# A gated cross-attention block on one core: another order in the opening, roots on ACT, three orderings in later steps

## The chip, the cores and the metric

The kernel runs on one core of one Trainium2 chip. The metric is the device time of one execution in microseconds. The core's engines run beside each other and each takes its own instructions in order: TensorE (PE: products and turns, PEld: weight loads), VectorE (DVE), ScalarE (ACT), GpSimd (POOL), and SyncE (SP), which only issues transfers here. They meet at semaphores.

## The reference, cut to what matters

x has 2 x 1024 tokens of 256, the context 2 x 77 rows of 256. Everything is float32.

```python
# normalised x attends to the normalised context and one null key (16 heads of 64)
xn = layer_norm(layernorm(x), ln_in_g, ln_in_b)
cn = layer_norm(context, ln_ctx_g, ln_ctx_b)
q, (k, v) = xn @ Wq, split(cn @ Wkv)
q, k = l2_normalize(q) * q_scale, l2_normalize(concat(k, null_k)) * k_scale
attn = softmax(q @ k.T * 8)                   # per head, 78 keys
out = layer_norm(concat(attn @ v) @ Wo, ln_out_g, ln_out_b)
x = x + tanh(g_xattn) * out
# feed-forward with a mask of active units, up to three passes
h = relu(layernorm(x) @ Wm.T)                 # first pass: 1024 units
ffn = h @ Wp.T                                # more passes only if the new mask is novel enough
x = x + tanh(g_ffn) * ffn
```

## The kernel before, in words

The 2048 tokens are 16 tiles of 128 rows (TILES), eight for each batch. A product of two float32 numbers is made of three products of a high and a low part (`three`), so most operands exist twice: ACT writes the high part (xnh, Wqh, ph, hh) and VectorE or POOL the low part, which is the number less its high part (xnl on POOL, Wql, pl and hl on VectorE).

The program is five lists written by hand, one for each engine. Nothing is scheduled: each engine takes its list in order, and a wait at the head of a list holds all that stands behind it.

*Opening* (steps before tile 0). SP loads the context, the first four tiles of x, single rows of parameters (L494 to L498), then whole weights: keys' half of Wkv, Wq, values' half of Wkv, more of x, and so on. VectorE takes mean and variance of the context and makes its inverse root with `rsqrt` (L39), a guess from the bits and three Newton steps, eleven operations that each wait for the one before. ACT normalises the context (`context`, cz), TensorE turns it, ACT scales it (`context_turned`, cT), and TensorE makes the keys (`keys`), turns two groups of x (`turn_x`), makes the values and then the queries of tiles 0 to 3. Ahead of each of the first waits TensorE runs turns of the identity that nobody reads (`keep_busy`). On VectorE `xn_whole(c)` reads a turned group of x, scaled, from which ACT makes xnh and POOL xnl (`xn_low`); `key_sums` sums the squares of the keys.

*Steps t = 0 to 15.* In step t TensorE makes the scores of tile t, turns the probabilities of tile t - 1 (`turn_probs`) and multiplies them by the values times Wo (`attend`). VectorE scales the scores into E, ACT takes exponentials (`exps`), VectorE sums them and takes the reciprocal (`sum_exps`, L1113), POOL multiplies E by it (`normalise`, L573). In steps 1, 3 and 5 a later group of x is turned as well (TURN), in steps 1, 6 and 9 the norms of the queries of four tiles are made (NORMS: a maximum on VectorE, Ln and Exp on ACT, a Newton step). POOL's list in a step is: the low part of a turned group if there is one, then `normalise(t)`, then the attention of tile t - 2 added to x. From step 9 on hidden tiles of the feed-forward fill TensorE between: `hidden_tile(n)` needs the low parts up to tile n - 2 (`hidden_low`).

*End.* After step 15 the last norms, the last hidden tiles and projections, and a search that decides whether more passes are needed. POOL splits w_c2 for it into high and low part (w_split: three casts, L642, three subtractions, L644).

Of the kernel before, what the change touches and what calls it, by code (L numbers as in the profile page):

```python
# [7 lines left out]
I32 = mybir.dt.int32  # L8
ALU = mybir.AluOpType
# [3 lines left out]
P = 128  # L13
HEADS, HD = 16, 64
SCALE = 8.0
LN_EPS = 1e-5
NORM_EPS = 1e-12
R = 0.7
RSQRT_GUESS = float(0x5F3759DF)
# [17 lines left out]


def rsqrt(dve, do, y, v, t):  # L39

    yi = y.bitcast(I32)
    do(dve.tensor_scalar(yi, v.bitcast(I32), 1, None, ALU.arith_shift_right))
    do(dve.tensor_scalar(yi, yi, -1.0, RSQRT_GUESS, ALU.mult, ALU.add))
    for _ in range(3):
        do(dve.tensor_tensor(t, y, y, ALU.mult))
        do(dve.scalar_tensor_tensor(t, t, -0.5, v, ALU.mult, ALU.mult))
        do(dve.scalar_tensor_tensor(y, t, 1.5, y, ALU.add, ALU.mult))


def flamingo_block(nc, x, ctx_in, g_xattn, g_ffn, Wq, Wkv, Wo, null_kv, q_scale, k_scale,  # L50
# [34 lines left out]
    with es:  # L85
# [185 lines left out]
        def later(name, shape, dt=F32):  # L271
# [31 lines left out]
        gate_in, wq_in, wk_in, wv_in, wo_in, wqT_in, ctx_dma, par_in, nullk_in, wm_in, wc_in = map(  # L303
            sem, ("gate_in", "wq_in", "wk_in", "wv_in", "wo_in", "wqT_in", "ctx_dma", "par_in", "nullk_in", "wm_in",
                  "wc_in"))
        y_out = [sem(f"y_out{c}") for c in range(CH)]
        y_last = sem("y_last")
# [6 lines left out]
        nbc_ready = sem("nbc_ready")  # L314
        nbx_ready, z_ready, z_more, pe_xT, xn_full, xn_hi, xn_lo = map(
# [38 lines left out]
        VBK = (4, 7, 5)  # L354
# [132 lines left out]
        def _(sp):  # L487
# [4 lines left out]
            sp.dma_start(cx[:, :, :], ctx_in.rearrange("b j d -> j b d")).then_inc(ctx_dma, 16)  # L492
            x_load(0)
            for s in range(2):  # L494
                half = slice(HD * s, HD * s + HD)
                sp.dma_start(rows[4:5, half], q_scale.rearrange("(o n) -> o n", o=1)).then_inc(par_in, 16)
                sp.dma_start(rows[5:6, half], k_scale.rearrange("(o n) -> o n", o=1)).then_inc(par_in, 16)
                sp.dma_start(rows[6:7, half], null_kv[1:2, :]).then_inc(par_in, 16)  # L498
            wkv_v = Wkv.rearrange("(k p) n -> p k n", p=P)
            sp.dma_start(Wkv_s[:, :, 0:INNER], wkv_v[:, :, 0:INNER]).then_inc(wk_in, 16)  # L500
# [52 lines left out]
        def _(pool):  # L553
# [62 lines left out]
            pool.wait_ge(tanh_done, 1)  # L616
            pool.wait_ge(out_in, 16 * 2)
# [8 lines left out]
            for t in range(TILES):  # L626
                if t in (6, 7):
                    wm_low(t - 6)
# [34 lines left out]
        def _(act):  # L663
# [211 lines left out]
            for n in range(3):  # L875
                a_high(n)
# [1027 lines left out]
```

## Time and profile before

| | us |
|---|---|
| median of 3 runs | 334.1 (333.52 to 334.35) |
| the profiled execution | 334.73 |
| its span, first to last instruction | 332.9 |
| busy: TensorE, its weight loads | 322.4, 285.7 |
| busy: VectorE, ACT, POOL | 225.2, 162.8, 120.6 |

The page says that TensorE is busy nearly all the time. Its products are pipelined, and their ends are modelled: the start of one and of the next tell its pace. In a row of the timeline, equal instructions that follow each other are merged (x8); a bracket at its end says how long the engine had been idle, and what released it.

### The profile page before, as it was taken

The page shows a single profiled execution, that of the slowest core. Times are in us where ns is not written, and L with a number is a line of the kernel's source. Part 1 is how long each engine was busy: PE and PEld are TensorE (multiplying, and loading weights), DVE is VectorE, ACT ScalarE, POOL GpSimd, SP SyncE. Part 2 cuts the span into 40 slices and gives each one's busy share as a digit, 9 for nine tenths or more (in the row PEclk, how much of TensorE's full clock was granted, in tenths as well). Part 3 has the DMA queues.
Part 4 walks back from the last instruction along what each step waited for, and adds up shares of the span by engine and source line. Part 5 has one row for each costly group of instructions (what it writes and reads, how often), then busy time and mean ns, then how long its engine had stood idle before and what let it go on. Part 6 is the DMA issues. An engine that isn't in the chain of part 4 may idle for free.

```text
span 332.9 us, 5093 instructions
## 1 busy us (share of the span) xinstructions
PE 322.4 (97%) x1900; PEld 285.7 (86%) x1900; DVE 225.2 (68%) x533; ACT 162.8 (49%) x334; POOL 120.6 (36%) x122
## 2 busy tenths in 40 slices
PE   6999999999999999999998999999999999999994
PEld 6478898789889898999887899998889998789994
DVE  4679986456758877887696865578675765543680
ACT  3688764435363556564754644325455325542411
POOL 4460013004413652776326643250440525900121
PEclk9999999999999999999999999999999999999999
DMA  5991000070000000000000000000000029000011
GB/s 157 396 339 61 1 2 0 0 253 1 2 0 1 2 0 2 1 1 2 0 1 2 0 0 2 0 2 0 1 2 1 2 71 243 3 0 2 0 66 66
DMA packets 10003, 14.02 MB, mean 42 GB/s; under 512 B 1243, under 2 KB 8825, under 8 KB 9849
## 3 DMA queue, kind: packets, MB, share of 16 engines
q1 hardware_dynamic: 9617, 13.66, 12.8%
q8 instruction: 16, 0.26, 0.3%
q14 instruction: 10, 0.08, 0.1%
q10 hardware_dynamic: 296, 0.01, 0.0%
q0 software_dynamic: 64, 0.01, 0.0%
HBM read 11.58 MB, written 2.10 MB: 41 GB/s over the span
## 4 chain that ended last, share of the span: by engine, by line
PE 73%; DVE 14%; ACT 6%; issue 2%; POOL 2%; DMA 2%; SPq 1%; POOLq 0%; DVEq 0%; ACTq 0%
PE ps L1415 16%; PE ps L1417 15%; PE ps L1416 15%; PE ps L1578 9%; PE ps L1600 5%; PE ps L1580 5%; PE ps L1549 3%; PE ps L1531 2%; DMA rows<-in_L_xattn_null_kv_dram 2%; DVE small L1080 1%; DVE small L1057 1%; DVE pl L1159 1%; PE ps L1767 1%; ACT ck L981 1%; DVE small L1115 1%
## 5 line engine op out<-in xcount | busy, mean ns | idle before, releaser
L576 POOL TENSOR_TENSOR E<-E,small 128x1248 f32<-128x1248 f32 x16 | 36.4, 2277 | 84.9 <-DVE small L1117 84.9
L1578 PE MATMUL ps<-VW,ph 128*128 128x512 f32 x160 | 58.7, 403 | 0.0
L818 ACT ACTIVATE ph<-ps 128x512 fp32r<-128x512 f32 (+1 forms) x48 | 23.6, 526 | 61.4 <-PE ps L1600 61.4
L1580 PE MATMUL ps<-VW,pl 128*128 128x256 f32 x160 | 44.9, 281 | 0.0
L1159 DVE TENSOR_TENSOR pl<-ps,ph 128x512 fp32r<-128x512 f32 (+1 forms) x48 | 27.4, 598 | 20.9 <-ACT ph L818 20.9
L1578 PEld LDWEIGHTS ps<-VW,ph 128*128 128x128 f32 x160 | 30.0, 188 | 6.9 <-issue 0.2
L1415 PE MATMUL ps<-Ah,xnh 128*128 128x390 f32 (+1 forms) x96 | 33.9, 353 | 0.0
L1416 PE MATMUL ps<-Al,xnh 128*128 128x390 f32 (+1 forms) x96 | 33.8, 352 | 0.0
L1417 PE MATMUL ps<-Ah,xnl 128*128 128x390 f32 (+1 forms) x96 | 33.8, 352 | 0.0
L1108 DVE TENSOR_TENSOR E<-ps,small 128x390 f32<-128x390 f32 (+1 forms) x48 | 27.1, 586 | 6.7 <-PE ps L1417 6.0
L570 POOL TENSOR_TENSOR xnl<-xf,xnh 128x512 fp32r<-128x512 f32 x8 | 10.3, 1284 | 56.8 <-ACT xnh L754 56.8
L1580 PEld LDWEIGHTS ps<-VW,pl 128*128 128x128 f32 x160 | 30.3, 189 | 0.3
L1415 PE MATMUL ps<-Wph,hh_a 128*128 128x256 f32 x96 | 27.7, 289 | 0.0
L1416 PE MATMUL ps<-Wpl,hh_a 128*128 128x256 f32 x96 | 27.1, 283 | 0.0
L1417 PE MATMUL ps<-Wph,hl_a 128*128 128x256 f32 x96 | 27.1, 283 | 0.0
L1212 DVE SCALAR_TENSOR_TENSOR hl_a<-ps,hh_a 128x512 fp32r<-128x512 f32 x24 | 16.3, 679 | 15.9 <-ACT hh_a L841 15.9
L1415 PE MATMUL ps<-Wqh,xnh 128*128 128x512 f32 x64 | 26.8, 418 | 0.1
L1417 PE MATMUL ps<-Wqh,xnl 128*128 128x512 f32 x64 | 25.2, 393 | 0.0
L1416 PE MATMUL ps<-Wql,xnh 128*128 128x512 f32 x64 | 25.0, 391 | 0.0
L1115 DVE TENSOR_REDUCE small<-E 128x16 f32<-128x1248 f32 x16 | 23.1, 1447 | 0.4 <-ACT E L785 0.4
L841 ACT ACTIVATE hh_a<-ps 128x512 fp32r<-128x512 f32 x24 | 14.3, 597 | 18.3 <-PE ps L1417 18.3
L1600 PE MATMUL ps<-ident,E 128*128 128x128 f32 x160 | 22.7, 272 | 0.4 <-POOL E L576 0.4
(201 smaller groups left out, 795.4 us busy)
## 6 DMA issues: line engine op xcount, KB each, us to landing
resid<-in_x_dram SPq DMA_DIRECT2D x4, 512.0 KB, 8.4
Wkv_s<-in_L_xattn_Wkv_dram SPq DMA_DIRECT2D x2, 1024.0 KB, 8.9
w_c<-in_L_ffn_Wc_dram SPq DMA_DIRECT2D x2, 768.0 KB, 7.5
out_dram<-yo SPq DMA_DIRECT2D x3, 512.0 KB, 9.0
wq_raw<-in_L_xattn_Wq_dram SPq DMA_DIRECT2D x1, 1024.0 KB, 9.0
wqT<-in_L_xattn_WqT_dram SPq DMA_DIRECT2D x1, 1024.0 KB, 13.9
Wo_s<-in_L_xattn_Wo_dram SPq DMA_DIRECT2D x1, 1024.0 KB, 17.2
wp_raw<-in_L_ffn_Wp_dram SPq DMA_DIRECT2D x1, 1024.0 KB, 5.9
```

The costliest lines, as they stand in the source:

```text
L576: pool.tensor_tensor(E[:, t % 2, 0:PACK].rearrange("p (h j) -> p h j", h=HEADS), E[:, t % 2, 0:PACK].rearrange("p (h j) -> p h j", h=HEADS ...
L818: act.activation(ph[:, k0:k1, :], ps[:, BT[n % 2], 0:P * (k1 - k0)].rearrange("p (m t) -> p m t", t=P), ACT.Copy).then_inc(p_hi, 1)
L1108: dve.tensor_tensor(E[:, t % 2, KEYS * h0:KEYS * (h0 + n)].rearrange("p (h j) -> p h j", h=n), ps[:, BS[g], 0:KEYS * n].rearrange("p (h j) ...
L1115: do(dve.tensor_reduce(den[:, t % 2, :], E[:, t % 2, 0:PACK].rearrange("p (h j) -> p h j", h=HEADS), AX.X, ALU.add))
L1159: dve.tensor_tensor(pl[:, k0:k1, :], ps[:, BT[n % 2], 0:P * (k1 - k0)].rearrange("p (m t) -> p m t", t=P), ph[:, k0:k1, :].bitcast(F32), A ...
L1212: dve.scalar_tensor_tensor(hl[f][:, j, :], ps[:, hidden_bank(n), :], 0.0, hh[f][:, j, :].bitcast(F32), ALU.max, ALU.subtract).then_inc(h_l ...
L1415: pe.matmul(dst, lh, rh, start=first, stop=False)
L1416: pe.matmul(dst, lh, rl, start=False, stop=False)
L1417: return pe.matmul(dst, ll, rh, start=False, stop=last)
L1578: pe.matmul(ps[:, BV, :], ph[:, m, :], VW[b][:, m, :, :].rearrange("p a c -> p (a c)"), start=m == 0, stop=False)
L1580: mm = pe.matmul(ps[:, BV, 0:D], pl[:, m, :], VWh[b][:, m, :], start=False, stop=m == KT - 1)
L1600: mm = pe.transpose(ps[:, BT[n % 2], P * (m - k0):P * (m - k0) + P], E[:, s % 2, P * m:P * m + P], ident[:, :])
```

## The change

1. SP: the doubled rows of parameters come as three transfers instead of six, and ahead of x; the keys' half of Wkv comes in two halves, one ahead of x and one behind. ACT issues the rows of the norms' parameters ahead of the gates.
2. `rsqrt` is gone. VectorE's variance goes to ACT, which takes Ln and Exp, and VectorE makes one Newton step: for the context, for the first tiles of x and for the others.
3. One of the two instructions of cz and of cT moves from ACT to VectorE, the second of cT with a bank of its own.
4. TensorE runs 30 turns of the identity instead of 44, and both batches' keys ahead of the turns of x; the values use other banks.
5. ACT: tanh of the gates moves from the start to step 0, between the squares of tile 6 and the exponentials of tile 0; POOL's scaling of G and TB by it moves into step 1. In the opening ACT's copies of the keys come between other work.
6. VectorE: in step 1 `sum_exps` stands ahead of the turned x and the norms, in step 9 one `hidden_low` ahead of `sum_exps`.
7. POOL waits for ACT's last z of the feed-forward (`zf_ready`) before it splits w_c2.

```diff
-            for s in range(2):
-                half = slice(HD * s, HD * s + HD)
-                sp.dma_start(rows[4:5, half], q_scale.rearrange("(o n) -> o n", o=1)).then_inc(par_in, 16)
...
+            for a, src in twice:
+                sp.dma_start(rows[a:a + 1, 0:P].rearrange("o (s n) -> o s n", s=2),
+                             src.unsqueeze(1).to_broadcast([1, 2, HD])).then_inc(par_in, 16)
...
+            sp.dma_start(Wkv_s[:, :, 0:512], wkv_v[:, :, 0:512]).then_inc(wk_in[0], 16)
             x_load(0)
...
+            sp.dma_start(Wkv_s[:, :, 512:INNER], wkv_v[:, :, 512:INNER]).then_inc(wk_in[1], 16)
...
             for t in range(TILES):
+                if t == 1:
+                    gated_parameters()
...
+            pool.wait_ge(zf_ready, CT * CH)
             pool.wait_ge(wc_in, 16 * 4)
...
+            def tanh_of_gates():
+                act.wait_ge(gate_in, 16 * 2)
+                act.activation(tg, gates, ACT.Tanh).then_inc(tanh_done, 1)
+                act.preload_act_table_set("natural_log_exp_and_others")
+
+            def root_guess(n, y, v, tt):
+                act.wait_ge(lv_ready, n + 1)
+                act.activation(tt, v, ACT.Ln).then_inc(act_chain, 1)
+                chain[0] += 1
+                act.wait_ge(act_chain, chain[0])
+                act.activation(y, tt, ACT.Exp, scale=-0.5).then_inc(lr_guess, 1)
...
             context_turned()
-            first_z(0)
+            keys(0, (0,))
+            first_norm()
+            first_z(0, 0, 2)
+            keys(0, (1,))
+            first_z(0, 2, 4)
+            squared_keys(0)
             wq_high(0)
             xn_high(0)
             wq_high(1)
-            keys(0)
-            squared_keys(0)
-            xn_high(1)
             keys(1)
             squared_keys(1)
             values(0)
             key_norms()
+            xn_high(1)
...
             squares(6)
+            tanh_of_gates()
             exps(0)
...
+            def refine(n, y, v, tt):
+                dve.wait_ge(lr_guess, n + 1)
+                do(dve.tensor_tensor(tt, y, y, ALU.mult))
+                do(dve.scalar_tensor_tensor(tt, tt, -0.5, v, ALU.mult, ALU.mult))
+                do(dve.scalar_tensor_tensor(y, tt, 1.5, y, ALU.add, ALU.mult))
...
+                if t == 1:
+                    sum_exps(t)
                 if t in TURN:
                     xn_whole(TURN[t])
...
+                if t == 9:
+                    hidden_low(n + 1)
+                if t != 1:
+                    sum_exps(t)
...
-            keep_busy(36)
+            keep_busy(26)
             turn_parameters()
-            keep_busy(4)
+            keep_busy(2)
             context_turn()
-            keep_busy(4)
+            keep_busy(2)
             keys(0)
+            keys(1)
             turn_x(0)
-            keys(1)
             turn_x(1)
```

VectorE in the opening, before, behind the first turn of x (xf is the turned x, ksq the squares of the keys, kn the keys, sq_a the squares of the queries of tile 0):

```order
L1075 TENSOR_SCALAR xf<-ps,small 128x256 x2
L1240 TENSOR_TENSOR Wql<-wq_raw,Wqh 128x1024 x2
L1075 TENSOR_SCALAR xf<-ps,small 128x256 x2
L1180 TENSOR_REDUCE small<-ksq 78x16 x2
L1184 TENSOR_SCALAR small<-small 78x32
L1188 TENSOR_TENSOR small<-small 78x32
```

and after:

```order
L1108 TENSOR_SCALAR xf<-ps,small 128x256 x2
L1213 TENSOR_REDUCE small<-ksq 78x16
L1274 TENSOR_TENSOR Wql<-wq_raw,Wqh 128x1024 x2
L1213 TENSOR_REDUCE small<-ksq 78x16
L1217 TENSOR_SCALAR small<-small 78x32
L1108 TENSOR_SCALAR xf<-ps,small 128x256 x2
```

The first batch's sum of squares has moved ahead of the low parts of Wq, the second turned group of x behind both sums.

POOL around steps 0 and 1, before (E is what it normalises, xnl_72 the low part of group 5 of x, G and TB the output norm's parameters):

```order
L619 TENSOR_SCALAR G<-G,small 128x256
L620 TENSOR_SCALAR TB<-TB,small 128x256
L623 MEMSET E 128x2x32
L570 TENSOR_TENSOR xnl_70<-xf,xnh_69 128x512
L576 TENSOR_TENSOR E<-E,small 128x1248
L570 TENSOR_TENSOR xnl_72<-xf,xnh_71 128x512
L576 TENSOR_TENSOR E<-E,small 128x1248 x2
```

and after:

```order
L608 MEMSET E 128x2x32
L561 TENSOR_TENSOR xnl_70<-xf,xnh_69 128x512
L567 TENSOR_TENSOR E<-E,small 128x1248
L615 TENSOR_SCALAR G<-G,small 128x256
L616 TENSOR_SCALAR TB<-TB,small 128x256
L561 TENSOR_TENSOR xnl_72<-xf,xnh_71 128x512
L567 TENSOR_TENSOR E<-E,small 128x1248 x2
```

The two scalings have moved behind the first normalising; the low part of group 5 stands between the normalising of tile 0 and that of tile 1 in both.

VectorE at the end of step 9, before (hl_a is the low part of a hidden tile, E the exponentials, ob the attention's output):

```order
L1097 SCALAR_TENSOR_TENSOR small<-small 128x64
L1115 TENSOR_REDUCE small<-E 128x16
L1117 RECIPROCAL small<-small 128x16
L1212 SCALAR_TENSOR_TENSOR hl_a<-ps,hh_a 128x512
L1134 TENSOR_TENSOR ob<-ps,ob 128x256
```

and after:

```order
L1130 SCALAR_TENSOR_TENSOR small<-small 128x64
L1245 SCALAR_TENSOR_TENSOR hl_a<-ps,hh_a 128x512
L1148 TENSOR_REDUCE small<-E 128x16
L1150 RECIPROCAL small<-small 128x16
L1167 TENSOR_TENSOR ob<-ps,ob 128x256
```

The low part of hidden tile 1 has moved ahead of the sum and its reciprocal.

## Rows read from the trace of the kernel before

**Rows 1.** The page, its first table: busy us (share) xinstructions

```profile
PE 322.4 (97%) x1900; PEld 285.7 (86%) x1900; DVE 225.2 (68%) x533; ACT 162.8 (49%) x334; POOL 120.6 (36%) x122
```

**Rows 2.** Timeline, opening: start us, us, engine, line, operation, out<-in, count, idle before

```profile
5.51 0.17 DVE L1031 TENSOR_SCALAR small<-small 77x2 f32<-77x2 f32 x1
...
7.85 0.16 DVE L1033 SCALAR_TENSOR_TENSOR small<-small 77x2 f32<-77x2 f32 x1
...
8.04 1.09 ACT L686 ACTIVATE cz<-cx,small 77x256 f32<-77x256 f32 x2 [0.38 <-DVE small L1033]
...
9.78 0.85 ACT L693 ACTIVATE cT<-ps,small 128x154 f32<-128x154 f32 x2 [0.64 <-PE ps L1477]
...
10.68 3.66 PE L1486 MATMUL ps<-Wkv_s,cT 128*77 128x512 f32 x8 [0.57 <-ACT cT L693]
...
17.24 1.27 POOL L570 TENSOR_TENSOR xnl<-xf,xnh 128x512 fp32r<-128x512 f32 x1
...
17.53 2.05 DVE L1240 TENSOR_TENSOR Wql<-wq_raw,Wqh 128x1024 fp32r<-128x1024 f32 x1 [0.31 <-ACT Wqh L698]
...
20.41 1.20 DVE L1180 TENSOR_REDUCE small<-ksq 78x16 f32<-78x1024 f32 x1
...
23.18 0.50 PE L1415 MATMUL ps<-Wqh,xnh 128*128 128x512 f32 x1
...
25.04 0.23 ACT L716 ACTIVATE small<-small 78x32 f32<-78x32 f32 x1
```

**Rows 3.** The keys' weights (line 500), issue at 3.56: us to landing

```profile
DMA to landing us min/median/max: 6.8/6.8/6.8
```

**Rows 4.** Timeline, a table load in the opening, and step 0

```profile
6.38 1.28 ACT L671 ACT_TABLE_LOAD   x1
...
73.26 1.25 ACT L785 ACTIVATE E<-E 128x1248 f32<-128x1248 f32 x1 [3.00 <-DVE E L1108]
...
76.43 2.28 POOL L576 TENSOR_TENSOR E<-E,small 128x1248 f32<-128x1248 f32 x1
...
79.52 1.04 PE L1600 MATMUL ps<-ident,E 128*128 128x128 f32 x8
```

**Rows 5.** Timeline, step 1

```profile
84.38 0.99 DVE L1075 TENSOR_SCALAR xf<-ps,small 128x256 f32<-128x256 f32 x2
...
86.71 1.29 POOL L570 TENSOR_TENSOR xnl<-xf,xnh 128x512 fp32r<-128x512 f32 x1 [8.00 <-ACT xnh L754]
86.74 1.45 DVE L1115 TENSOR_REDUCE small<-E 128x16 f32<-128x1248 f32 x1
...
88.56 2.27 POOL L576 TENSOR_TENSOR E<-E,small 128x1248 f32<-128x1248 f32 x1 [0.56 <-DVE small L1117]
...
90.88 1.09 PE L1600 MATMUL ps<-ident,E 128*128 128x128 f32 x8 [0.39 <-POOL E L576]
```

**Rows 6.** Timeline, step 9

```profile
177.32 0.63 DVE L1212 SCALAR_TENSOR_TENSOR hl_a<-ps,hh_a 128x512 fp32r<-128x512 f32 x1
...
178.00 0.50 PE L1415 MATMUL ps<-xch_a,Wmh 128*128 128x512 f32 x1 [0.84 <-DVE hl_a L1212]
```

**Rows 7.** Timeline, behind step 15

```profile
280.76 3.28 POOL L642 CAST w_split<-w_c 128x1024 fp32r<-128x1024 f32 x3 [2.77 <-DMA w_c<-in_L_ffn_Wc_dram]
...
282.04 0.89 DVE L1149 SCALAR_TENSOR_TENSOR small<-small 128x1 f32<-128x1 f32 x1
...
283.16 0.60 ACT L830 ACTIVATE z<-resid,small 128x256 f32<-128x256 f32 x1 [2.49 <-DVE small L1150]
...
283.81 1.09 PE L1615 MATMUL ps<-ident,z 128*128 128x128 f32 x8 [0.37 <-ACT z L830]
...
285.11 0.50 PE L1415 MATMUL ps<-xch_a,Wmh 128*128 128x512 f32 x1 [0.21 <-DVE hl_b L1212]
```

**Rows 8.** Half microseconds of the opening: busy us and instructions by engine, granted clock, DMA

```profile
2.50:3.00 0.50, 0.50 (x4) 0.50 (x3) 0.00 (x0) 0.00 (x0) 0.50 (x2) 1.00 0.34 95
...
6.00:6.50 0.50, 0.50 (x7) 0.50 (x6) 0.40 (x4) 0.32 (x2) 0.00 (x0) 1.00 1.45 337
```

More of the change, by code:

```diff
@@ L36, in do @@
         self.eng.wait_ge(self.sem, self.n)
[L39 to L47, printed above, removed]
 def flamingo_block(nc, x, ctx_in, g_xattn, g_ffn, Wq, Wkv, Wo, null_kv, q_scale, k_scale,
@@ L684, in context @@
                 act.wait_ge(nbc_ready, 1)
-                for b in range(B):
-                    act.activation(cz[:, b, :], cx[:, b, :], ACT.Identity, scale=rs_all[0:J, b:b + 1],
-                                   bias=nb_all[0:J, b:b + 1]).then_inc(cz_ready, 1)
+                act.activation(cz[:, 0, :], cx[:, 0, :], ACT.Identity, scale=rs_all[0:J, 0:1],
+                               bias=nb_all[0:J, 0:1]).then_inc(cz_ready, 1)
             def context_turned():
@@ L691, in context_turned @@
                 act.wait_ge(pe_czT, 1)
-                for k in range(DK):
-                    act.activation(cT[:, k, :], ps[:, 5, B * J * k:B * J * k + B * J], ACT.Identity,
-                                   scale=cx_gb[:, 0, k:k + 1], bias=cx_gb[:, 1, k:k + 1]).then_inc(cT_ready, 1)
+                act.activation(cT[:, 0, :], ps[:, 5, 0:B * J], ACT.Identity,
+                               scale=cx_gb[:, 0, 0:1], bias=cx_gb[:, 1, 0:1]).then_inc(cT_ready, 1)
             def wq_high(k):
@@ L698, in wq_high, with keys @@
                 act.activation(Wqh[:, k, :], wq_raw[:, k, :], ACT.Copy).then_inc(wq_hi, 1)
-            def keys(b):
-                for n in range(2):
+            def keys(b, halves=(0, 1)):
+                for n in halves:
                     act.wait_ge(pe_k, 2 * b + n + 1)
@@ L876, in _ @@
                 a_high(n)
+            later_norm()
             first_z(1, 0, 2)
@@ L1232, in _ @@
             context_norm()
-            first_stats(0, 2)
             parameters()
-            first_stats(2, CT)
+            context_turned()
+            first_stats(0, CT)
             first_norm()
             xn_whole(0)
+            key_sums(0)
             for h in range(DK):
@@ L1241, in _ @@
                                   ALU.subtract).then_inc(wq_lo, 1)
+            key_sums(1)
             xn_whole(1)
-            key_sums(0)
-            key_sums(1)
             scale_keys()
@@ L1310, in _ @@
                     query_norms(NORMS[t])
-                sum_exps(t)
+                if t == 9:
+                    hidden_low(n + 1)
+                if t != 1:
+                    sum_exps(t)
                 if y is not None:
                     add_ffn(y)
-                if n is not None:
+                if n is not None and t != 9:
                     hidden_low(n + 1)
```

80 lines of the change are left out of this document (47 added, 33 removed).

## The prediction

> **What bounds the kernel now.** I read the page's table of engines first: TensorE is busy 97% of the span [rows 1], so a change is worth what it takes from TensorE's path, and what it adds there. The view of waits then gives TensorE's few stops, and the timeline around each shows what ended it: the opening up to the first product of the queries, one stop in step 1, one in step 9, two near 284 us. Behind the opening TensorE is the pace of all engines, so an offset won there is carried to the end as long as no other engine becomes late. Each part of the change lies at one of these places.
>
> **Opening, up to the keys.** The context's chain is: variance on VectorE, eleven small operations for the root, normalising on ACT, turn on TensorE, scale on ACT, first product of the keys at 10.68 [rows 2]. (1) From the variance at 5.51 to the shift at 7.85 pass 2.34; the shift hands over at 8.04. Now the variance (0.17) goes to ACT for Ln and Exp (0.23 each by the key norms' row [rows 2], 0.55 with both handovers), then three small operations of 0.2: the shift starts at 5.51 + 0.2 + 0.55 + 0.6 = about 6.8 instead of 7.85: 1.05 earlier. (2) Normalising takes 1.09 for two instructions; VectorE does one of them beside ACT: 0.5 less. (3) The scale takes 0.85 for two: 0.4 less. Sum 1.95: the keys may start at 8.7. The table that ACT needs is loaded ahead, since tanh's table no longer comes first. The parameters' rows now stand before x in SP's queue, as three DMAs where there were six; their turn no longer lies behind x's half megabyte.
> The keys' weights: the whole megabyte was issued at 3.56 and landed 6.8 later, 10.4 [rows 3]. In halves around x the same bytes stand ahead of the second half, so it lands at about 10.2 to 10.4; the first half goes before x and has its time. The keys of one batch fill 3.45 (3.66 in [rows 2] with the drain of the last product), so the second half is wanted 1.7 after the first, at 10.4: no wait, or a few tenths. x lands later by its half megabyte, which is hidden: x is turned only behind both keys now, at 8.7 + 6.9 = 15.6.
>
> **Opening, behind the keys.** All TensorE work from first key product to first query product fills at most 23.18 - 10.68 = 12.5 [rows 2], so by its own work TensorE would reach the queries at 21.2, 2.0 earlier. But the turn of x has moved behind the second keys, and VectorE's order behind it is now xn_whole(0), key_sums(0), the two low parts of Wq, and the queries wait for both. From the turn's end at about 16.3: 0.99, then 1.20 for the sums [rows 2] gives 18.5. About then POOL runs xn_low(0): it follows xf (17.3) and ACT's xnh, some 0.8 later by an estimate, and with its 1.27 [rows 2] lasts from 18.1 to 19.4. Before, the second low part started at 17.53 beside that operation, which ended at 18.51, and ended 1.07 after it: it was held as long as POOL ran. So I put the first low part's end at 19.4 + 1.07 = 20.5 and the second's at 21.7. The queries start at 21.7: 1.5 earlier, not 2.0. Behind it ACT and VectorE are about as tight (key_sums(1) and xn_whole(1) come after the low parts, and ACT's values and squares wait for them); I take off 0.3, bounded by 0 and by one key_sums, 1.2. The later root of the other x tiles loses eight small operations on VectorE's path, which helps to keep the 1.2. Term: **-1.2**, bounds -2.0 and 0.
>
> **Idle turns.** Fourteen fewer turns stand ahead of waits, so they take nothing from the sum; what they are for is a question of the clock (rivals).
>
> **Tanh in step 0.** Two table loads of 1.28 and 0.2 of tanh, 2.8 in all, are put ahead of the exponentials of step 0, where ACT sat idle 3.00 [rows 4]. Cost 0; if it took longer, POOL's normalising ends at 78.71 and TensorE wants it at 79.52, so the first 0.8 over are free [rows 4]. The trace bounds the load from below at its 1.28. The Trainium skill, "ScalarE: Activation LUTs", section "What ACT_TABLE_LOAD costs", adds a drain of about 1.38 to each load of 1.28; by that the switch costs 5.5, 2.5 over the gap, and TensorE would lose 2.5 - 0.8 = 1.7. What the trace shows speaks against it: behind the second load, which ends at 7.66, ACT starts at 8.04 [rows 2, 4].
>
> **Step 1.** The sum of the exponentials moves ahead of xn_whole(5), and the two scalings of G and TB stand on POOL behind the first normalising. The scalings are hidden: POOL waits from 78.71 [rows 4] to 86.71 [rows 5]. The sum and its reciprocal hold VectorE 1.7 (from 86.74 to just ahead of 88.56 [rows 5]). POOL's order is not changed: xn_low(5) still stands ahead of normalising tile 1, and it needs xn_whole(5), the maximum, Ln, Exp and xnh, a chain that ran from 84.38 to 88.00 [rows 5]. Started 1.7 later it ends at 89.7. Normalising tile 1 starts there instead of at 88.56, and TensorE, which already stops for it (0.39 in [rows 5]), goes on 1.1 later. VectorE gains the early sum, but the one who reads it stands in line behind the operation that was put back. Term: **+1.1**, bounds -0.5 (the whole stop goes) and +1.7.
>
> **Step 9.** The low part of hidden tile 1 moves ahead of the sum. TensorE waited 0.84 for it, until 178.00; it ran at 177.32 behind the sum and can run some 1.5 earlier, by the sum's duration [rows 5, 6]. Then nothing is late: the sum ends 0.65 later, and normalising has over a microsecond until TensorE has done the next scores. Term: **-0.9**, bounds -1.0 and -0.5.
>
> **POOL's wait near the end.** It looks like an ordering wait. But the three casts of w_split (3.28 from 280.76) ran beside the small operations of the last norm: one took 0.89 where its kind takes 0.16, and ended as the second of the casts did, at 282.9 [rows 2, 7]. ACT's last z waited for them until 283.16, TensorE for z until 283.81, and then again at 285.11 for a low part that ACT could only start behind z [rows 7]. Now the casts wait for that very z, so the chain is 0.7 shorter by that row, and up to 1.0 if another of its four was held too. The brackets of the two stops, 0.37 and 0.21, count from the modelled end of the product before; counted from its start and the pace of the products they cost 0.5 and 0.4. POOL starts the casts when z ends, about 283.1 instead of 280.76, and w_split is ready 2.3 later; what reads it is the search behind the last products, which I take for cover enough without a row. Term: **-0.9**, bounds -1.0 and 0.
>
> **Sum.** -1.2 + 1.1 - 0.9 - 0.9 = -1.9. The profiled execution took 334.73, its span 332.9 and 1.8 around it; that is 0.6 above the median of the runs, 334.1. From the execution 332.8, on the median's scale **332.2 us**. About 1.0 us (0.3%) is what a measurement of this kernel can tell from no change.
>
> **Rivals.**
> A. Step 1 does what its move looks like: POOL gets the sum early and TensorE's stop there goes, -0.5 instead of +1.1: 330.6. For it: the sum is what ended POOL's wait before [rows 5]. Against: the order of POOL, above.
> B. The opening brings nothing: the second half of the weights lands late, or the low parts of Wq and what follows absorb all. 334.1 - 0.7 = 333.4. For it: 10.4 landed against 10.4 needed, with the memory queue full.
> C. The switch of tables costs more than the row of a load: 332.2 + 1.7 = 333.9. Against it: the 8.04 above.
> D. The clock, the case that ends slower. Early turns came 4 in half a microsecond, later ones 7, while the row of the granted clock reads 1.00 in both [rows 8]: nearly twice the pace, the step between 1.2 and 2.4 GHz, which came in the course of the turns. With ten turns fewer in front TensorE stands idle longer ahead of the keys. If it falls back there, the keys and values run at half pace: a stretch of T at the low level costs T/2. If it lasts into the second batch's keys, 3.2, it costs 1.6: 333.8. It ends slower than before by more than 1.0 from T = 5.8 on; through both keys at the low level, 6.9, 3.45 are lost: 335.7. Against: TensorE stands idle 0.57 ahead of the keys today, and they run at 3.66/8 = 0.46 a product all the same [rows 2]; at the low level a product would take 0.9. The Trainium skill, "TensorE: Matmul & The Clock Gate", Part 1, says that activity releases the throttle and idleness brings it back; that speaks against taking turns away, and would give this rival's time.
>
> **How the numbers follow.** Forecast 58%, A 11%, B 15%, C 7%, D 9%. The forecast's own range is 331.2 to 333.2 (bounds of the opening and of the end stage). Range 330.7 to 333.8: it takes in B, part of A and C, and leaves out D's worse half and A with a full opening. Faster by over 0.3% means below 333.1: most of the forecast (0.54), all of A, a quarter of B: 0.69. Slower, above 335.1: D's worse half and little else, 0.06. Same: 0.25.
>
> **What would show it.** The first key product at about 8.7 with no wait on weights; the first query product at about 21.7, waiting on the second low part of Wq, whose first one lies under xn_low(0). In step 1, TensorE's stop ahead of the turned probabilities grows from 0.4 to about 1.5, released by POOL, and POOL by ACT's xnh. In step 9 no stop for the low part; near 282 (shifted) the small operations at 0.16 each and no stops before the last turn. Wrong if the keys start after 10, if the step 1 stop shrinks, if exponentials of step 0 start late behind a table load, or if keys take over 0.43 a piece.

## The result: 333.14 us, 1.1 less than before, where 1.9 less was forecast

The changed kernel took 333.14 us (median of 7 runs, 333.12 to 333.65), the kernel before 334.27 beside it; the ratio is 0.9972, with a 95% interval of 0.996 to 0.9984. That is faster, clear of noise, and inside the range given. But the medians lie 1.1 us apart, and the ratio is worth 0.28%, or 0.9 us: about half of the 1.9 (0.57%) that was forecast, from 334.1 to 332.2. The profiled execution took 333.65, its span 331.9, 1.0 less than the span of before.

The page's first table hardly moves. It shows the same TensorE share, as [rows 1]:

```profile
PE 321.3 (97%) x1886; PEld 284.8 (86%) x1886; DVE 224.2 (68%) x511; ACT 164.5 (50%) x339; POOL 121.2 (37%) x122
```

So the difference has to be read where it arises. The start of the same product in the two timelines gives a ledger. How much later a product starts is called its offset; what the offset gains or loses from one row to the next is what that stretch cost or brought:

| TensorE's product | before | after | offset | this stretch | forecast |
|---|---|---|---|---|---|
| first product of the queries | 23.18 | 23.17 | -0.01 | 0.0 | -1.5 |
| turned probabilities of tile 0 | 79.52 | 79.41 | -0.11 | -0.1 | +0.3 |
| of tile 1 | 90.88 | 91.80 | +0.92 | +1.0 | +1.1 |
| of tile 8, last part | 171.91 | 172.83 | +0.92 | 0.0 | 0 |
| of tile 9 | 182.93 | 182.69 | -0.24 | -1.2 | -0.9 |
| of tile 10 | 196.47 | 196.71 | +0.24 | +0.5 | 0 |
| of tile 15 | 263.22 | 263.47 | +0.25 | 0.0 | 0 |
| first product of the search | 293.58 | 292.77 | -0.81 | -1.1 | -0.9 |

Two stretches differ from the forecast: the opening, and step 10. The view of waits of the changed kernel (who waits, for whom: us in total, times, longest) names what TensorE now stops for:

```profile
PE ps L1524 <- DMA Wkv_s<-in_L_xattn_Wkv_dram: 2.1, 2, 1.3
...
PE ps L1453 <- DVE xf L1108: 1.3, 1, 1.3
PE ps L1453 <- DVE Wql L1274: 0.9, 1, 0.9
...
PE ps L1453 <- DVE hl_a L1245: 0.2, 1, 0.2
```

The two stops for weights and the one for Wql lie in the opening, the one for xf in step 1, the one for hl_a in step 10.

**The opening.** Timeline of the changed kernel, SP's issues, TensorE and VectorE, which answers to [rows 2, 3]:

```profile
1.21 0.69 SPq L486 DMA_DIRECT2D rows<-in_L_xattn_q_scale_dram  x1
...
3.14 0.42 SPq L489 DMA_DIRECT2D Wkv_s<-in_L_xattn_Wkv_dram  x1
3.60 0.46 SPq L480 DMA_DIRECT2D resid<-in_x_dram  x1
4.11 0.51 SPq L491 DMA_DIRECT2D Wkv_s<-in_L_xattn_Wkv_dram  x1
...
9.08 1.91 PE L1524 MATMUL ps<-Wkv_s,cT 128*77 128x512 f32 x4 [1.30 <-DMA Wkv_s<-in_L_xattn_Wkv_dram]
...
11.79 5.38 PE L1524 MATMUL ps<-Wkv_s,cT 128*77 128x512 f32 x12 [0.80 <-DMA Wkv_s<-in_L_xattn_Wkv_dram]
...
17.71 1.00 DVE L1108 TENSOR_SCALAR xf<-ps,small 128x256 f32<-128x256 f32 x2 [3.99 <-PE ps L1473]
18.62 1.20 DVE L1213 TENSOR_REDUCE small<-ksq 78x16 f32<-78x1024 f32 x1
19.86 3.16 DVE L1274 TENSOR_TENSOR Wql<-wq_raw,Wqh 128x1024 fp32r<-128x1024 f32 x2
...
23.17 0.47 PE L1453 MATMUL ps<-Wqh,xnh 128*128 128x512 f32 x1 [0.93 <-DVE Wql L1274]
```

Both parts of cT end at 8.14 instead of 10.63: 2.49 earlier, where 1.95 was forecast. The root, the normalising and the scale gave the 1.95. The other 0.55 come from the context itself, which landed 1.5 earlier. Timeline of VectorE, before, then after:

```profile
4.45 0.75 DVE L1028 BATCH_NORM_STATS2 small<-cx 77x6 f32<-77x256 f32 x2 [4.45 <-DMA cx<-in_ctx_dram]
```

```profile
2.92 0.75 DVE L1052 BATCH_NORM_STATS2 small<-cx 77x6 f32<-77x256 f32 x2 [2.92 <-DMA cx<-in_ctx_dram]
...
3.99 1.14 DVE L1055 TENSOR_SCALAR small<-small 77x2 f32<-77x2 f32 x1
```

The variance (L1055) gave 1.0 of it back: it took 1.14 instead of the 0.17 of [rows 2], beside a memset on POOL that ended at 5.11.

But the first half of the weights lands at 9.0, and the second is used from 11.79, where 10.2 to 10.4 was forecast. From there on VectorE's list runs as worked out (xn_whole, the sum, the two low parts of Wq in 3.16), only 1.4 later, and the queries start where they started before. How late the bytes came is seen in what the transfers moved from 2.5 us on, in 40 slices of 0.69 us. First before, then after:

```profile
GB/s 85 26 70 145 241 328 332 363 423 405 411 429 399 411 423 411 401 366 360 344 352 347 349 349 344 350 372 323 333 317 304 331 344 341 235 37 19 0 0 0
```

```profile
GB/s 6 6 5 1 9 188 288 399 390 375 335 408 432 417 387 429 417 417 380 380 349 346 349 350 349 349 349 344 352 346 327 311 310 332 350 291 165 33 0 12
```

Up to 10.1 us that is 1.9 MB before and 1.4 MB after. Before, SP issued x, the first large transfer, ahead of the six rows; bytes came slowly at first, and at over 300 GB/s from 6 us on:

```profile
1.23 0.41 SPq L490 DMA_DIRECT2D resid<-in_x_dram  x1
```

Now the three rows come first, and each takes 0.56 to 0.69 of SP's time where one of the six took 0.25 to 0.36: 1.81 for three against 1.62 for six. The first large transfer is issued at 3.14, 1.9 later; nothing much flows until 6 us, and over 300 GB/s from 7.3 on.

That the rows alone hold it back is not shown. The transfer issued at 3.14 moved next to nothing for 2.4 us more. From 3.5 to 5.5 us the queues moved (packets, MB, share of the DMA engines; by what they carry q1 is SP's queue and q10 ACT's):

```profile
q10 hardware_dynamic: 164, 0.00, 3.7%
...
q1 hardware_dynamic: 4, 0.00, 0.1%
```

ACT's packets are those of the two gates, which the change issues behind the norms' rows, at 2.14 and 2.59 instead of 0.74 and 1.17. So the rows ahead on SP's queue and the gates beside them on ACT's are two possible causes, and no run moves one without the other. (In the kernel before, ACT's queue moved 254 packets from 2.5 to 5.5 us and SP's 0.27 MB beside them, so the gates do not stop a transfer altogether.)

**Step 1.** Timeline of the changed kernel, which answers to [rows 5]:

```profile
84.25 1.44 DVE L1148 TENSOR_REDUCE small<-E 128x16 f32<-128x1248 f32 x1
...
85.89 0.94 DVE L1108 TENSOR_SCALAR xf<-ps,small 128x256 f32<-128x256 f32 x2
...
86.89 0.49 PE L1453 MATMUL ps<-Wqh,xnh 128*128 128x512 f32 x1 [1.32 <-DVE xf L1108]
...
89.46 2.28 POOL L567 TENSOR_TENSOR E<-E,small 128x1248 f32<-128x1248 f32 x1
...
91.80 1.09 PE L1638 MATMUL ps<-ident,E 128*128 128x128 f32 x8
```

TensorE stops 1.32, but at 86.89, for xn_whole(5) itself, and no longer at the turned probabilities, where [rows 5] show 0.39 and the forecast about 1.5. The second half of the queries writes the bank in which group 5 stood turned (`if 1 in halves and i in (8, 10, 12)`, lines 1495 and 1496, waits for xn_full there), so TensorE needs xn_whole(5) directly. POOL's chain ran as forecast behind it: the normalising starts at 89.46 (89.7 forecast) and ends at 91.74, and TensorE, held up earlier, comes to the turned probabilities at 91.80 by its own pace. Without the stop at 86.89 it would have waited here, until about the same time.

**Steps 9 and 10.** After, then before, POOL and VectorE (L595 and L604 are the low parts of Wp on POOL, L1180, L1181 and L1147, L1148 small operations of the norms on VectorE):

```profile
177.17 1.44 DVE L1148 TENSOR_REDUCE small<-E 128x16 f32<-128x1248 f32 x1
...
178.98 2.27 POOL L567 TENSOR_TENSOR E<-E,small 128x1248 f32<-128x1248 f32 x1 [9.56 <-DVE small L1150]
...
183.53 5.61 POOL L595 TENSOR_TENSOR Wpl<-wp_raw,Wph 128x256 fp32r<-128x256 f32 x8
...
187.93 0.53 DVE L1180 TENSOR_TENSOR small<-small 128x2 f32<-128x2 f32 x1
188.50 0.66 DVE L1181 SCALAR_TENSOR_TENSOR small<-small 128x2 f32<-128x2 f32 x1
...
191.80 0.50 PE L1453 MATMUL ps<-xch_a,Wmh 128*128 128x512 f32 x1 [0.19 <-DVE hl_a L1245]
```

```profile
182.05 5.63 POOL L604 TENSOR_TENSOR Wpl<-wp_raw,Wph 128x256 fp32r<-128x256 f32 x8
...
187.85 0.15 DVE L1147 TENSOR_TENSOR small<-small 128x2 f32<-128x2 f32 x1
188.03 0.16 DVE L1148 SCALAR_TENSOR_TENSOR small<-small 128x2 f32<-128x2 f32 x1
```

The stop of step 9 [rows 6] is gone. But the sum of step 9 now ends later, POOL's normalising starts at 178.98 instead of 177.48, and its low parts of Wp run to 189.1 instead of 187.7. VectorE's small operations, which came just behind them before, now stand beside them and take 0.53 and 0.66.

**Behind step 15.** Timeline after, which answers to [rows 7]:

```profile
281.74 0.16 DVE L1181 SCALAR_TENSOR_TENSOR small<-small 128x1 f32<-128x1 f32 x1
...
282.32 0.60 ACT L842 ACTIVATE z<-resid,small 128x256 f32<-128x256 f32 x1 [1.41 <-DVE small L1183]
...
282.99 3.26 POOL L638 CAST w_split<-w_c 128x1024 fp32r<-128x1024 f32 x3 [4.76 <-ACT z L842]
283.54 1.03 PE L1653 MATMUL ps<-ident,z 128*128 128x128 f32 x8
```

The casts stand behind z, the small operations take 0.16, and the last turn has no bracket: TensorE stops for neither z nor hl_b.

### The profile page after: what moved, and what is told of

It reads as the page before. It is cut to its first block, busy times and chain, and to the rows that moved or that the text cites. A ratio compares the mean times of both kernels' runs of the same rounds, so it can differ in the third digit from the quotient of the medians.

```text
span 331.9 us, 5047 instructions
## 1 busy us (share of the span) xinstructions
PE 321.3 (97%) x1886; PEld 284.8 (86%) x1886; DVE 224.2 (68%) x511; ACT 164.5 (50%) x339; POOL 121.2 (37%) x122
## 4 chain that ended last, share of the span: by engine, by line
PE 83%; DVE 10%; DMA 2%; ACT 2%; SPq 1%; issue 1%; POOL 0%; POOLq 0%; DVEq 0%; ACTq 0%
PE ps L1453 18%; PE ps L1455 17%; PE ps L1454 17%; PE ps L1616 10%; PE ps L1618 5%; PE ps L1638 5%; PE ps L1587 3%; DMA Wkv_s<-in_L_xattn_Wkv_dram 2%; PE ps L1569 2%; PE ps L1524 2%; DVE small L1090 1%; PE ps L1653 1%; DVE small L1113 1%; DVE kn L1226 1%; DVE Wql L1274 1%; PE ps L1473 1%
## 5 line engine op out<-in xcount | busy, mean ns | idle before, releaser
L561 POOL TENSOR_TENSOR xnl<-xf,xnh 128x512 fp32r<-128x512 f32 x8 | 11.2, 1394 | 54.8 <-ACT xnh L766 54.8
L1148 DVE TENSOR_REDUCE small<-E 128x16 f32<-128x1248 f32 x16 | 23.1, 1446 | 0.4 <-ACT E L797 0.4
```

The source lines that it names most:

```text
L1148: do(dve.tensor_reduce(den[:, t % 2, :], E[:, t % 2, 0:PACK].rearrange("p (h j) -> p h j", h=HEADS), AX.X, ALU.add))
```

## Experiments

Each is the changed kernel with one edit. Times are medians, set beside the change's 333.14; the kernel before, run again beside each group of them, took 334.1 to 334.3. Since the keys start between 8.99 and 9.36 in executions with the same opening, an edit's own effect is read from the offsets, here counted against the change: by how much the offset grows or shrinks across the stretch that the edit touches.

**The early sum of step 1 taken back** (s1_undone):

```diff
-                if t == 1:
-                    sum_exps(t)
                 if t in TURN:
...
-                if t != 1:
-                    sum_exps(t)
+                sum_exps(t)
```

> The changed kernel with one part taken back: the sum of the exponentials of tile 1 stands again behind the turned group 5 of x and the norms. Theory (POOL's list): POOL meets the low part of group 5 before the normalising of tile 1, so the early sum only made xn_whole(5), and with it POOL, later; in the trace the turned probabilities of tile 1 lie 0.11 ahead of the kernel before at 83.07 and 0.92 behind it at 91.80. Taken back, POOL's normalising of tile 1 starts near 88.5 instead of 89.46, TensorE goes on 1.0 earlier, and the time falls by 0.8 to 1.1, to about 332.1. Rival (the sum ahead helps, and the loss comes from the two scalings of G and TB that went to this step, or from elsewhere): the time stays at 333.1 or rises by some tenths.

332.40, 0.74 less (0.8 to 1.1 was expected); 1.04 by the offsets across step 1. The place of the sum costs what the ledger says. That POOL's list is the reason does not follow: the next run asks for that.

**POOL's list turned round** (s1_pool):

```diff
+                if t == 1:
+                    normalise(t)
                 if t in TURN:
                     xn_low(TURN[t])
-                normalise(t)
+                if t != 1:
+                    normalise(t)
```

> The changed kernel with its early sum of tile 1, and on POOL the normalising of tile 1 now ahead of the low part of group 5. Theory (POOL's list): the sum, ready at 85.9, is now used at once, the normalising runs 86.0 to 88.3, TensorE's stop in step 1 goes altogether, also the 0.39 of the kernel before: 1.4 less than the change, about 331.8. The low part starts at 88.3, when its operand is ready anyway, and its reader is two steps later. Rival (TensorE's stop has another cause than POOL's order): not below the kernel that only takes the early sum back, about 332.1 or more.

333.63: nothing gained. Timeline of this kernel in step 1:

```profile
86.00 2.27 POOL L567 TENSOR_TENSOR E<-E,small 128x1248 f32<-128x1248 f32 x1 [5.71 <-DVE small L1153]
...
86.62 1.70 DVE L1124 TENSOR_SCALAR small<-small 128x64 f32<-128x64 f32 x1
...
86.76 0.50 PE L1456 MATMUL ps<-Wqh,xnh 128*128 128x512 f32 x1 [1.32 <-DVE xf L1111]
```

The normalising does run at 86.00, 3.5 earlier than in the change, and TensorE stops 1.32 for xf all the same. The theory fell: POOL's order alone changes nothing, since xn_whole(5) holds TensorE first, and as long. The same row pair shows the maximum of the norms (L1124) at 1.70, where it takes 0.18 in the change: it stands beside POOL's normalising until that ends at 88.27.

**The sum between the two places** (s1_mid), behind xn_whole(5) and the maximum, ahead of the Newton step:

```diff
-                if t == 1:
-                    sum_exps(t)
                 if t in TURN:
                     xn_whole(TURN[t])
                 if t in NORMS:
                     sums_max(NORMS[t])
+                if t == 1:
+                    sum_exps(t)
                 if t >= 2:
                     inverse_roots(t)
```

> The changed kernel with the sum of tile 1 behind xn_whole(5) and the maximum of the norms, and ahead of the norms' Newton step: between the old place and the new one. The traces of the two kernels with the early sum show what TensorE waits for in step 1: not POOL, but xn_whole(5) itself (1.32, ahead of the second half of the queries), since the turned group 5 stands in the bank that these queries write. Theory: here xn_whole(5) runs as early as before, so that wait does not come, and the sum is ready 0.3 to 0.5 earlier than at its old place, so the 0.39 that TensorE waited for POOL's normalising shrinks: 0.1 to 0.4 below the kernel that only takes the early sum back, 332.0 to 332.3. Rival (POOL's normalising begins when the low part of group 5 ends, not when the sum does, and holds the small operations of the norms): no better than that kernel, 332.4 or a few tenths above.

333.62, 1.2 above s1_undone: the rival, and further than the few tenths that it had. TensorE no longer waits for xf or for E, but the view of waits shows a new stop of 1.5 for the low part of the probabilities, because VectorE is held:

```profile
87.09 1.08 DVE L1128 TENSOR_TENSOR small<-small 128x64 f32<-128x64 f32 x1
...
88.05 2.28 POOL L567 TENSOR_TENSOR E<-E,small 128x1248 f32<-128x1248 f32 x1
...
88.21 2.20 DVE L1129 SCALAR_TENSOR_TENSOR small<-small 128x64 f32<-128x64 f32 x1
```

Two operations that take 0.23 each elsewhere last until POOL's low part and then POOL's normalising end. The sum, a reduction, takes its 1.45 beside POOL's low part of 1.29 in [rows 5]. The Trainium skill, "SBUF — State Buffer", section "Who interferes with whom", says that a VectorE instruction with two inputs in SBUF shares a read port with a GpSimd instruction that reads SBUF, that the later of the two waits for the whole of the other, and that a reduction is spared; these rows agree with all three. The maximum of s1_pool, which reads one tensor, was held as well (1.70).

**Keys from one half of the weights** (one_half). Both halves of the keys are made from the first half of the weights, so the second half of the keys is a copy:

```diff
-                    pe.wait_ge(wk_in[n], 16)
+                    pe.wait_ge(wk_in[0], 16)
...
-                                       Wkv_s[:, k, 512 * n:512 * n + 512], start=k == 0, stop=k == DK - 1)
+                                       Wkv_s[:, k, 0:512], start=k == 0, stop=k == DK - 1)
```

> The changed kernel, in which the keys of both halves are made from the first half of the weights, so that TensorE never waits for the second (the keys' second half is then a copy of the first; every transfer and every instruction stays). Theory (the second half, landing at 11.8 where 10.4 was forecast, is what the opening lacks): the stop of 0.80 ahead of the second group of keys goes, keys end at 16.2 instead of 17.0, VectorE starts xn_whole(0) at 16.9 instead of 17.7 and queries(0) start at 22.2 to 22.5 instead of 23.17; time lower by 0.6 to 0.9. Rival (x's chain, or Wq, is as late as the second half): queries(0) stay at 22.9 to 23.3 and the time at 333.1.

332.48, 0.66 less; 0.64 by the offset at tile 0, carried to the end (0.79 when counted from the start of the keys). Timeline:

```profile
9.23 7.06 PE L1524 MATMUL ps<-Wkv_s,cT 128*77 128x512 f32 x16 [1.45 <-DMA Wkv_s<-in_L_xattn_Wkv_dram]
...
22.58 0.47 PE L1453 MATMUL ps<-Wqh,xnh 128*128 128x512 f32 x1 [1.04 <-DVE Wql L1274]
```

So the stop of 0.80 is worth 0.6 to 0.8, over half of the 1.1 that the opening lacks; the first half is late besides (1.45 here).

**The second half ahead of x** (wk_swap):

```diff
-            x_load(0)
             sp.dma_start(Wkv_s[:, :, 512:INNER], wkv_v[:, :, 512:INNER]).then_inc(wk_in[1], 16)
+            x_load(0)
```

> The changed kernel with two transfers of the opening exchanged: the second half of the keys' weights stands ahead of the first tiles of x. Theory 1 (the second half bounds the opening): it lands 1.0 to 1.7 earlier than now, when TensorE's second group of keys starts at 11.79, and keys run through from 9.08 to about 16.0. x lands by its half megabyte later, 11.7 instead of 10.4; its normalised tiles were ready at 16.3 and would be at about 17.5, and TensorE then waits for those: queries(0) at 23.1 to 23.7, the time 332.9 to 333.7. Theory 2 (the weights alone bound it, x has slack): queries(0) at 22.2, time 332.2.

333.70, 0.56 more, queries at 23.68: theory 1. Keys run through from 9.22, and then TensorE waits for the normalised tiles of x, 0.17 and 0.81 (the view of waits: ACT z, 1.0 in two stops). x has no slack to give.

**Large transfers ahead of the rows** (wk_early): both halves of the weights and then x go first, the rows go to ACT's queue, and the gates are issued later:

```diff
-            for a, src in twice:
-                sp.dma_start(rows[a:a + 1, 0:P].rearrange("o (s n) -> o s n", s=2),
...
+            sp.dma_start(Wkv_s[:, :, 512:INNER], wkv_v[:, :, 512:INNER]).then_inc(wk_in[1], 16)
             x_load(0)
-            sp.dma_start(Wkv_s[:, :, 512:INNER], wkv_v[:, :, 512:INNER]).then_inc(wk_in[1], 16)
...
             for a, src in enumerate((ln_in_g, ln_in_b, ln_ctx_g, ln_ctx_b)):
                 act.dma_start(rows[a:a + 1, :], src.rearrange("(o n) -> o n", o=1)).then_inc(gb_in, 16)
-            act.dma_start(gates[:, 0:1], g_xattn.partition_broadcast(P)).then_inc(gate_in, 16)
+            for a, src in twice:
+                act.dma_start(rows[a:a + 1, 0:P].rearrange("o (s n) -> o s n", s=2),
...
             context_turned()
+            act.dma_start(gates[:, 0:1], g_xattn.partition_broadcast(P)).then_inc(gate_in, 16)
```

> The changed kernel with the three doubled rows of parameters issued on ACT's queue in place of the two gates (which go behind the scaling of the turned context), so that SP issues the keys' weights, both halves, and x right behind the context: at 1.2, 1.7 and 2.1 instead of 3.14, 4.11 and 3.60. Theory (the large transfers started 1.9 late, because the three rows ahead of them took 1.8 of SP's time to issue): the first half lands near 7, the second near 8.5, x near 9; keys start when cT is ready, 8.2 to 8.7, and end near 15.3; Wq and the rest land 1.9 earlier too; queries(0) at 21.3 to 21.9, 1.3 to 1.9 earlier, and the time falls by 1.0 to 1.7, to 331.4 to 332.1. Rival 1 (the rows land later behind the big transfers, as in the kernel before, where TensorE waited for them until 8.51): keys not before 9, gain under 0.6. Rival 2 (what is won ahead of the queries is lost behind them, VectorE being as late): queries(0) earlier, but the products from 40 us on no more than 0.3 earlier, time 332.8 or more.

338.41, 5.3 more: rival 1, and far past it. TensorE's turn of the parameters waits for the rows:

```profile
11.00 0.24 PE L1508 MATMUL ps<-ident,rows 7*128 7x7 f32 x1 [3.73 <-DMA rows<-in_L_xattn_null_kv_dram]
```

Half-kilobyte rows issued beside megabytes are turned at 11.00, in the change at 6.55. Three stretches (length; busy time and instructions of PE, PEld, DVE, ACT, POOL; granted clock; DMA share; GB/s) show the transfers and the clock:

```profile
3.00:3.50 0.50, 0.50 (x5) 0.50 (x4) 0.00 (x0) 0.00 (x0) 0.50 (x1) 1.00 1.08 274
...
11.00:12.00 1.00, 1.00 (x6) 0.98 (x7) 0.39 (x2) 0.00 (x0) 0.00 (x0) 0.50 1.06 426
...
18.00:19.00 1.00, 1.00 (x3) 0.30 (x2) 0.49 (x3) 0.40 (x1) 0.37 (x1) 1.00 0.93 312
```

The large transfers do come early here, 274 GB/s from 3.0 to 3.5 us, where the change moved 9. But the gates are out of the way too: ACT's queue moves 5 packets from 2.5 to 5.5 us, where it moved 173 in the change, and 265 from 12.5 on, when the gates are issued. So this run does not tell the rows from the gates.

And more is lost than the wait: after 3.73 idle the granted clock is 0.50 (1.2 GHz), and it stays there up to 17 us. So what rival D describes does happen, here after a stop of 3.73; the change runs its key products at 1.00 after its stop of 1.30.

**Wq's first parts ahead** (wq_ahead), in the 4 us in which VectorE stood idle ahead of xn_whole(0):

```diff
+            wq_high(0)
             first_z(0, 2, 4)
             squared_keys(0)
-            wq_high(0)
...
-            xn_whole(0)
-            key_sums(0)
-            for h in range(DK):
+            def wq_low(h):
...
+            wq_low(0)
+            xn_whole(0)
+            key_sums(0)
+            wq_low(1)
```

> The changed kernel with one order changed in the opening: ACT makes the first high part of Wq ahead of the third and fourth normalised tile of x, and VectorE the first low part ahead of xn_whole(0), in the 4 us in which it stood idle before 17.71. Theory (behind the keys the queries wait for VectorE's list: xn_whole 1.0, sums 1.2, two low parts 3.16, one after the other up to 23.02): with 1.6 taken out of that list the second low part ends near 21.9, queries(0) start when the values end, at 22.24, 0.9 earlier, the scaled keys are ready 1.1 earlier, and the time falls by 0.6 to 0.9. Rival (TensorE is then held elsewhere in the opening, by the second group's turn or by the keys' norms): queries(0) earlier, but the products at 40 us no more than 0.3 earlier than in the changed kernel.

332.78, 0.36 less (0.6 to 0.9 was expected). The queries start at 22.18, without a stop, 1.19 earlier when counted from the start of the keys; at tile 0 0.61 of it is left. The rest went to a new stop, the turned keys waiting for ACT's values:

```profile
28.58 1.17 PE L1555 MATMUL ps<-ident,kn 78*128 78x78 f32 x12 [0.40 <-ACT VB L738]
```

The bracket counts from the modelled end of the product before. Counted by the starts, as in the ledger, the turned keys take 1.97 up to the next product (27.75 to 29.72) where the change takes 1.41, and these 0.56 are all that is missing.

**Half of Wp's low parts later** (wp_late):

```diff
                     wp_low(0)
-                    wp_low(1)
...
                 normalise(t)
+                if t == 10:
+                    wp_low(1)
                 add_attention(t - 2)
```

> The changed kernel with one piece of POOL's list moved: the second four low parts of Wp behind the normalising of tile 10 instead of ahead of it. Theory (step 10's new loss: the low parts now run until 189.1, because the normalising of tile 9 starts 1.5 later behind the moved sum, and while they run, VectorE's small operations of the norms take 0.53 and 0.66 instead of 0.16, so the sum and the low part of a hidden tile come 1.0 later and TensorE stops at 191.80): the small operations take 0.16 again, the stop goes, and TensorE is 0.4 to 0.5 earlier from step 10 on; time 332.6 to 332.8. Rival (the sum of tile 9 being late is enough by itself): the stop at 191.8 stays, time 333.1.

332.89, 0.25 less (0.3 to 0.5 was expected); 0.47 by the offsets across step 10. POOL's first four low parts are over before the norms, which take 0.16 again, and the stop is gone:

```profile
183.52 2.84 POOL L595 TENSOR_TENSOR Wpl<-wp_raw,Wph 128x256 fp32r<-128x256 f32 x4
...
187.69 0.16 DVE L1182 SCALAR_TENSOR_TENSOR small<-small 128x2 f32<-128x2 f32 x1
```

**Step 9 as before** (s9_undone):

```diff
-                if t == 9:
-                    hidden_low(n + 1)
...
-                if n is not None and t != 9:
+                if n is not None:
                     hidden_low(n + 1)
```

> The changed kernel with the order of step 9 as before (the low part of hidden tile 1 behind the sum). Theory: TensorE stops for it again (0.84 by its bracket, 1.16 by the offsets), but the sum ends 0.65 earlier, POOL's list of steps 9 and 10 runs earlier, its low parts of Wp end before the norms of step 10, and the stop at 191.8, 0.48, is gone: 0.6 to 0.8 above the change, 333.7 to 333.9. Rival (the new stop in step 10 has nothing to do with the moved sum): 1.1 to 1.2 above, 334.3, with that stop still there.

334.11, 0.97 more, between the times of the two theories. The offsets and the stops decide: 1.15 lost in step 9 (the stop is back at 0.83), 0.48 won back in step 10, whose stop is gone, 0.67 on balance. The stop in step 10 comes with the moved sum.

**POOL's wait taken away** (no_zf):

```diff
-            pool.wait_ge(zf_ready, CT * CH)
```

> The changed kernel without POOL's wait ahead of the casts of w_split. Theory: the casts start when their data lands, about 280, and hold the small operations of the last norm; one or two of them take 0.5 to 0.9 instead of 0.16, the last z starts 0.5 to 1.0 later, and TensorE, which lost nothing there in the changed kernel, stops again: 0.7 to 1.1 above the change, 333.8 to 334.2. Rival (TensorE is 0.25 later here than in the kernel before, so the casts, which wait for a transfer, fall elsewhere): within 0.3 of the change.

334.25, 1.1 more (0.84 by the offsets). Two small operations of the last norm stand beside the casts again and take 0.32 and 0.89:

```profile
280.68 3.27 POOL L637 CAST w_split<-w_c 128x1024 fp32r<-128x1024 f32 x3 [2.59 <-DMA w_c<-in_L_ffn_Wc_dram]
...
281.95 0.89 DVE L1181 SCALAR_TENSOR_TENSOR small<-small 128x1 f32<-128x1 f32 x1
```

**The opening alone** (opening_only): the edits of s1_undone, s9_undone and no_zf together.

> The changed kernel with the order of steps 1 and 9 as before and without POOL's wait near the end: what is left is the opening, the roots on ACT, tanh in step 0 and the two scalings in step 1. Theory (the opening brings nothing: queries(0) at 23.17 against 23.18, the product at 79.4 just 0.11 earlier): 333.9 to 334.3, within 0.3 of the kernel before. Rival (the opening is worth its forecast of 1.2 and the traces of two executions hide it): 332.9 to 333.3.

333.83, ratio to the kernel before 0.9987 (0.997 to 1.0004): not told apart from no change. By the offsets 0.2 to 0.3 are won and kept.

**Three findings together** (best0): the edits of s1_undone, wq_ahead and wp_late.

> Three findings together in the changed kernel: the sum of tile 1 at its old place, the first parts of Wq ahead on ACT and VectorE in the opening, the second four low parts of Wp behind the normalising of tile 10. Alone they gave 0.74, 0.36 and 0.25 below the change by the medians (0.98, 0.61 and 0.50 by the offsets of TensorE's products in their stretches). Theory (they lie at places of their own and add up): 331.2 to 331.8. Rival (an offset won early is eaten where VectorE or ACT is as late as TensorE): 331.9 to 332.4.

331.27 (331.20 to 331.55, 6 runs), ratio to the kernel before 0.9916 (0.9894 to 0.9939): 1.9 less than the change and faster than both kernels. By the offsets it is 0.67 ahead of the change at tile 0, 1.71 behind step 1, 2.25 behind step 10. Alone the three gave 0.61, 1.04 and 0.47 there, 2.12 in all: by the offsets the parts add up (by the medians they gave 1.35 alone and 1.87 together).

## Why the prediction was off, step by step

- **The context's chain**: right in its three steps, which gave the 1.95. That the keys could have started at 8.2, not 8.7, is luck: the context landed 1.5 earlier, which no term had, and 0.55 of it remained. The keys then had to wait for weights.
- **The keys' weights**: this step failed. "The same bytes stand ahead of the second half, so it lands at about 10.2 to 10.4": the halves came into use at 9.08 and 11.79. The bytes are the same, but SP issues the first large transfer 1.9 later, behind the rows, and it moved next to nothing before 5.5. Only the number of the rows' transfers was looked at, not what one takes SP, and not that x had been issued ahead of them. Whether the rows or the gates held the bytes stays open. The stop for the second half alone cost 0.6 to 0.8 (one_half). It is what rival B described, at 15%; its 333.4 lies 0.3 above the result.
- **Behind the keys**: right in its working. The turn of x starts at 17.00, the low parts end at 23.02, 6.0 later, as the forecast had it (15.6 and 21.7: 6.1). The queries wait for the second low part, as written. The term was -1.2 and came out at 0.0 to -0.1.
- **Idle turns, rival D**: no cost; 12 key products from 11.79 to 17.00 make 0.43 each, at a granted clock of 1.00.
- **Tanh in step 0, rival C**: right, no cost. Both loads and tanh run from 70.17 to 72.97, the 2.8 of the sum, and the exponentials start at 73.15 instead of 73.26, when VectorE has finished E. The drain behind each load, from which rival C took its price, does not show: tanh starts 0.02 after the first load, the exponentials 0.18 after the second.
- **Step 1**: the size was right (+1.03 for +1.1), the stop wrong. The forecast had POOL's list and a growing stop at the turned probabilities. TensorE stopped ahead of them, for xn_whole(5), at a bank that it wanted to write; the forecast had followed xn_whole(5) only to POOL's low part. POOL's chain was as late as forecast, but hidden behind that stop, and POOL's list turned round changed nothing. Both waits come from the sum's place ahead of xn_whole(5); that they ended within 0.1 of each other, and the size so came out right, is luck. Rival A fell with it.
- **Step 9**: -1.16 for -0.9, but "then nothing is late" failed: the sum that was put back moved POOL's subtractions under the norms of step 10, +0.48. On balance -0.7.
- **POOL's wait near the end**: right, -1.06 for -0.9 in the trace; taking it away costs 0.8 to 1.1.

In sum: the opening gave 1.1 less than its term, step 10 took 0.5 that had no term, and the end and step 9 gave 0.4 more than theirs, which makes the 1.1 between the forecast and the ledger's -0.81. The range was right only by its width, the size was not.

## What to carry to other kernels

When a small transfer is moved ahead of a large one, work out the issuing engine's time up to the first large one, look in the trace when that one's first bytes move, and shift everything that lands by it; and when the reverse is tried, ask first when the small one would land. When work is moved on VectorE, follow POOL's next instructions too: a piece of POOL's work that slides under small operations can cost them its whole duration, as 2.20 instead of 0.23 in s1_mid. And for every operation that is put back, look for all who wait for it, the reader of its output and the next writer of its input's bank.

## What was not expected of the hardware

- A row's transfer whose source is repeated took SP 0.56 to 0.69 us to issue, a plain one of half the size 0.25 to 0.36.
- On ACT's queue beside megabytes on SP's, the same rows were there at 11.00 instead of by 6.55.
- The first large transfer of the change, issued at 3.14, moved next to nothing before 5.5, while ACT's queue moved the gates' packets. With the gates issued later and the rows on ACT's queue, large transfers issued at 1.21 and 1.67 moved 274 GB/s from 3.0 to 3.5 us.
- After a stop of 3.73 us TensorE's granted clock was 0.50, up to 17 us; after stops of up to 1.59 (s1_undone, ahead of the keys) it was 1.00. The Trainium skill, "TensorE: Matmul & The Clock Gate", Part 1, says that idleness brings the throttle back; this trace agrees.
- Of VectorE's operations beside POOL, small ones of 128x64, 128x2 or 128x1 elements grew from 0.16 or 0.23 up to 2.20, and the variance of the context beside a memset from 0.17 to 1.14. The reductions kept their 1.45, and a reciprocal beside POOL's low part in s1_mid its 0.25.
